# Full attention on one core: value matmuls in two column halves, rows turned by one transpose, a lead of twelve units

## What was changed

Each value matmul of 512 query columns becomes two of 256. The first halves of the four heads stand ahead of the third score of a block, the second halves behind the fourth; in the second block of a query half both stand ahead of the third. The maxima are laid out by head and then by query tile, so that one transpose of 48 rows replaces four of 12, and ScalarE copies 48 partitions x 128 instead of 12 x 512. The lead goes from 13 units to 12.

```diff
-    LEAD = KT + 5
+    LEAD = KT + 4
...
-                high, mid, low = (max_parts[:, c, :, :, k] for k in range(MROWS))
+                high, mid, low = (max_parts[:, c, :, k, :] for k in range(MROWS))
...
-                nc.scalar.activation(max_rows[:, c, :], ps_score[TURN % BANKS][0:GH * MROWS, 0:CH // 2].bitcast(BF16),
+                nc.scalar.activation(max_rows[:, c, :], ps_score[TURN % BANKS][0:TURNED, 0:P // 2].bitcast(BF16),
                                      ACT.Copy).then_inc(bank_read, 1)
...
-                for q in range(QT):
-                    mm = nc.tensor.transpose(
-                        ps_score[TURN % BANKS][0:GH * MROWS, 0:CH // 2].bitcast(BF16)[:, q * P:(q + 1) * P],
-                        max_parts[:, c, q].rearrange("p h k -> p (h k)"), t["identity_bf"][:, :])
-                mm.then_inc(bank_ready, 1)
+                nc.tensor.transpose(ps_score[TURN % BANKS][0:TURNED, 0:P // 2].bitcast(BF16),
+                                    max_parts[:, c].rearrange("p a k n -> p (a k n)"), t["identity_bf"][:, :]
+                                    ).then_inc(bank_ready, 1)
...
-            def values(g, j, n, final=False):
+            def values(g, j, n, half, final=False):
                 c, k = divmod(n, KT)
-                pe.wait_ge(bank_read, used(g, *slot_at(n, GH - 1, final)))
-                if k == 0:
+                cols = slice(half * CH // 2, (half + 1) * CH // 2)
+                if half == 0:
+                    pe.wait_ge(bank_read, used(g, *slot_at(n, GH - 1, final)))
+                if half == 0 and k == 0:
                     pe.wait_ge(out_kept, 2 * g + (c + 1))
                 for h in range(GH):
-                    mm = nc.tensor.matmul(ps_out[32 * h:32 * h + VW, :], t["v_slots"][:, j, k, h, :],
-                                          probs[:, n % RING, h], start=(k == 0), stop=(k == KT - 1))
-                mm.then_inc(values_done, 1)
+                    mm = nc.tensor.matmul(ps_out[32 * h:32 * h + VW, cols], t["v_slots"][:, j, k, h, :],
+                                          probs[:, n % RING, h, cols], start=(k == 0 and half == 0),
+                                          stop=(k == KT - 1 and half == 1))
+                if half:
+                    mm.then_inc(values_done, 1)
...
+                    def weigh(n, half):
+                        if n >= LAG:
+                            values(g, j, n - LAG, half, final)
+                        elif not (first and j == 0):
+                            values(g - 1, (j - 1) % NG, BLOCKS + n - LAG, half)
+
                     for n in range(BLOCKS):
+                        late = n % KT != LAG - 1
...
                             if i == VALUES_AT:
-                                if n >= LAG:
-                                    values(g, j, n - LAG, final)
-                                elif not (first and j == 0):
-                                    values(g - 1, (j - 1) % NG, BLOCKS + n - LAG)
+                                weigh(n, 0)
+                                if not late:
+                                    weigh(n, 1)
                             scores(g, j, n, i, final, first and j == 0)
                             next(ahead, None)
+                        if late:
+                            weigh(n, 1)
```

More of the change, by code:

```diff
@@ L62 @@
 LOW_CREDIT = 4
+TURNED = GH * MROWS * TPC
 OUT_INC = 16
@@ L512, in place_rows @@
                 for h in range(GH):
-                    at = HALF * (h % 2) + SROWS
+                    at, own = HALF * (h % 2) + SROWS, MROWS * TPC * h
                     sp.dma_start(t["q_stack"][at:at + MROWS, 2 * j + h // 2, c * CH:(c + 1) * CH],
-                                 max_rows[MROWS * h:MROWS * (h + 1), c, :]).then_inc(rows_placed[c], 16)
+                                 max_rows[own:own + MROWS * TPC, c, :]).then_inc(rows_placed[c], 16)
             def place_out(b, g, j, c):
@@ L688, in first_pass @@
                             dve.wait_ge(parts_ready, 2 * g + (c - 1))
-                        nc.vector.tensor_reduce(row_max[:, c, q, h:h + 1],
+                        nc.vector.tensor_reduce(row_max[:, c, h, q:q + 1],
                                                 ps_max[k % 2][:, :, :].rearrange("p a k -> p (a k)"),
@@ L803, in _ @@
             for n in range(BLOCKS - LAG, BLOCKS):
-                values(NG * B - 1, NG - 1, n, True)
+                for half in range(2):
+                    values(NG * B - 1, NG - 1, n, half, True)
 def after(engine, sem, count):
@@ L1705, in build @@
             sb("v_slots", [P, NG, TPB, GH, VW], scope=first)
[L1706 to L1710, removed]
+            sb("row_max", [P, 2, GH, TPC], scope=first)
+            sb("max_rest", [P, 2, GH, TPC], scope=first)
+            sb("zeros", [P, GH, TPC], scope=first)
+            sb("max_parts", [P, 2, GH, MROWS, TPC], BF16, scope=first)
+            sb("max_rows", [TURNED, 2, P], BF16, scope=first)
             with ExitStack() as parts:
```

## The computation

```python
q = proj(Wq, bq); k = proj(Wk, bk); v = proj(Wv, bv)      # (4, 16, 1024, 8)
scores = jnp.einsum('bhqd,bhkd->bhqk', q, k) * scale
attn = jax.nn.softmax(scores, axis=-1)
ctx = jnp.einsum('bhqk,bhkd->bhqd', attn, v)
return ctx.transpose(0, 2, 1, 3).reshape(bs, seq_len, HIDDEN) @ Wo + bo
```

## Baseline

| what | value |
|---|---|
| median of 3 runs | 1521.23 us (1520.12 to 1525.25) |
| the profiled execution | 1522.96 us, its span 1520.8 us |
| first row-maximum reduce starts | 76.12 us |
| last value matmul starts | 735.6 us |
| busy in 100 to 740 us | PE 608.56, DVE 580.09, ACT 559.93, POOL 70.28 us |
| granted TensorE clock in 100 to 740 us | 0.99 of full speed |
| idle DVE before `row_max` reduces, whole span | 25.0 us, of which 20.2 us ended by `ps_max` matmuls |

### Its profile

The page is one execution under the profiler, slowest core; times in us unless marked ns, Lnnn a source line. Parts: engine busy times, 40 slices in busy tenths (PEclk is TensorE's granted clock), DMA queues, the critical chain, the costliest instruction groups (busy, mean ns, idle before and its releaser), DMA issues.

```text
span 1520.8 us, 28798 instructions
## 1 busy us (share of the span) xinstructions
PE 1404.1 (92%) x10974; PEld 598.5 (39%) x10974; DVE 1199.7 (79%) x1426; ACT 1115.2 (73%) x1956; POOL 562.7 (37%) x487
## 2 busy tenths in 40 slices
PE   6689999999999999998768999999999999999986
PEld 3312222222222222222135555555555555555552
DVE  3599999999999999994167777777777877777763
ACT  3618888888888888888536776667776667677753
POOL 3300001031100110001067665666666666766630
PEclk9959999999999999999789999999999999999998
DMA  3941311111111111110111111011111111111001
GB/s 87 245 159 65 95 31 47 37 50 47 36 36 54 50 36 36 33 29 23 52 29 36 34 32 29 23 36 30 36 30 36 29 31 28 34 32 37 22 9 55
DMA packets 51474, 71.32 MB, mean 47 GB/s; under 512 B 10467, under 2 KB 22925, under 8 KB 51213
## 3 DMA queue, kind: packets, MB, share of 16 engines
q1 hardware_dynamic: 51341, 69.50, 17.2%
HBM read 24.52 MB, written 23.33 MB: 31 GB/s over the span
## 4 chain that ended last, share of the span: by engine, by line
PE 40%; ACT 5%; issue 2%; DVE 2%; POOL 1%; DMA 0%; ACTq 0%; DVEq 0%; POOLq 0%
PE ps_qk L1032 7%; PE ps_turn L1084 4%; PE ps_turn L1046 4%; PE ps_sim L1098 4%; PE ps_b L1129 4%; PE ps_a L1205 3%; PE ps_turn L1021 2%; PE ps_sim L1068 2%; PE ps_turn L1112 2%; ACT q_t L1330 1%; ACT v_aug L1303 1%; PE ps_a L1155 1%; PE ps_b L1136 1%; PE ps_b L1163 1%; PE ps_sim L1061 1%
## 5 line engine op out<-in xcount | busy, mean ns | idle before, releaser
L689 DVE TENSOR_REDUCE row_max<-ps_max 128x1 f32<-128x1024 f32 x512 | 603.2, 1220 | 25.0 <-PE ps_max L724 20.2
L661 ACT ACTIVATE probs<-ps_score 128x512 f32<-128x512 f32 x1024 | 528.8, 603 | 76.0 <-PE ps_score L751 75.6
L724 PE MATMUL ps_max<-k_stack,q_stack 48*128 48x512 bf16 x1024 | 352.1, 399 | 12.3 <-PEq L141 7.8
L751 PE MATMUL ps_score<-q_stack,k_stack 51*128 51x512 bf16 x1024 | 310.4, 385 | 24.5 <-ACT probs L661 23.8
L765 PE MATMUL ps_out<-probs,v_slots 128*16 128x512 f32 x2048 | 272.6, 599 | 0.0
L1638 POOL TENSOR_TENSOR turned<-unit,table 128x1024 f32<-128x1024 f32 x64 | 151.0, 2360 | 251.9 <-DVE unit L1483 251.9
L751 PEld LDWEIGHTS ps_score<-q_stack,k_stack 51*128 51x128 bf16 x1024 | 76.7, 94 | 349.7 <-ACT probs L661 317.4
L571 POOL TENSOR_TENSOR max_parts<-zeros,row_max 128x16 bf16<-128x16 f32 x32 | 7.4, 231 | 549.7 <-DVE row_max L689 549.7
L1642 POOL TENSOR_TENSOR turn_sin<-unit,table 128x512 f32<-128x512 f32 x128 | 160.3, 1275 | 0.0
L1646 POOL TENSOR_TENSOR turned<-turned,turn_sin 128x1024 f32<-128x1024 f32 x64 | 151.3, 2364 | 5.0
L1032 PE MATMUL ps_qk<-wqkv,shifted 128*128 128x512 f32 x256 | 122.6, 602 | 4.2 <-DVE unit L1483 4.2
(11 more groups left out here) (172 smaller groups left out, 2063.4 us busy)
## 6 DMA issues: line engine op xcount, KB each, us to landing
v_mix<-v_aug SPq DMA_DIRECT2D x128, 130.0 KB, 2.3
part_rows<-qk_parts SPq DMA_DIRECT2D x48, 256.0 KB, 6.1
head_rows<-head_out SPq DMA_DIRECT2D x32, 256.0 KB, 2.6
q_stack<-part_rows SPq DMA_DIRECT2D x32, 192.0 KB, 4.2
k_stack<-part_rows SPq DMA_DIRECT2D x32, 192.0 KB, 5.1
x_tok<-in_L_attn_x_dram SPq DMA_DIRECT2D x8, 256.0 KB, 3.2
q_stack<-max_rows SPq DMA_DIRECT2D x128, 3.0 KB
xa<-head_rows SPq DMA_DIRECT2D x4, 512.0 KB, 4.9
```

The costliest lines, as they stand in the source:

```text
L661: nc.scalar.activation(probs[:, n % RING, h], ps_score[slot % BANKS][:, :], ACT.Exp, scale=ATT_SCALE).then_inc(bank_read, 1)
L689: nc.vector.tensor_reduce(row_max[:, c, q, h:h + 1], ps_max[k % 2][:, :, :].rearrange("p a k -> p (a k)"), AX.X, ALU.max).then_inc(max_tak ...
L724: mm = nc.tensor.matmul(ps_max[k % 2][:, half, :], t["q_stack"][rows, 2 * j + pair, q * P:(q + 1) * P], t["k_stack"][rows, 2 * j + pair, h ...
L751: nc.tensor.matmul(ps_score[slot % BANKS][:, :], t["k_stack"][rows, 2 * j + pair, k * P:(k + 1) * P], t["q_stack"][rows, 2 * j + pair, c * ...
```

## Measured

Faster: a run takes 3.0% less time than it did.

The kernel takes 1476.11 us after the change (median, 1474.32 to 1480.44) against 1522.39 us before it: 0.970 of the time, with a 95% interval of 0.9675 to 0.9725, or 46 us less. That is beyond the low end of the forecast range (1493 to 1512 us). The profiled execution took 1474.32 us, its span is 1472.2 us.

What follows compares the result with a forecast made beforehand. VectorE and a ScalarE-TensorE loop were taken to share the limit, VectorE alone afterwards. Idle time of 18.6 us plus 5 us after the last reduce, 23.6 us, less about 1 us, gave 1499 us, between 1493 and 1512 us.

Steps and rivals of the forecast that it cites:

- the loop: Between ScalarE and TensorE, 2.38 us per block before; splitting the value matmuls was to bring it to about 2.15 us.
- what a half costs: On TensorE, half of a block's value matmuls was to take about 0.56 us, with 0.13 us of the 0.98 us as switching.
- the feared slow case: If a half is mostly fixed cost: at 0.75 us nothing is won, at 0.85 us about 1577 us; slower 0.09.
- the forecast 2.0 us: TensorE's work per block after the split, including four score and maximum pairs of some 0.22 us.
- ScalarE's idle time: Waiting of 0.32 us per block after four exponentials taking 2.06 us; was to nearly vanish with the split.
- VectorE alone sets the pace: After the change, VectorE's reduces at 2.376 us a block bound the kernel; 31 half groups times 0.60 us idle gives 18.6 us.
- the tail and the lead: After the last reduce, 13 blocks at 2.38 us become 12 at about 2.15 us: 5 us less.
- the turn: One transpose of 48 rows was to cut ScalarE's copy of the turned rows from 0.57 to about 0.27 us.
- The wait for GpSimd: Turns come one block closer to their maxima and may wait for GpSimd; about 1 us set aside.

## Review

### Why the prediction was wrong

**The main cause of the outcome.** Moving half of each block's value matmuls (the values, in short) behind the fourth score breaks a loop in which ScalarE and TensorE waited for each other. Two waits of the loop, in the trace before:

```profile
401.06 2.06 ACT L661 ACTIVATE probs<-ps_score 128x512 f32<-128x512 f32 x4 [0.32 <-PE ps_score L751]
401.08 0.38 PE L751 MATMUL ps_score<-q_stack,k_stack 51*128 51x512 bf16 x1
...
401.71 0.09 PEld L751 LDWEIGHTS ps_score<-q_stack,k_stack 51*128 51x128 bf16 x1 [0.28 <-ACT probs L661]
```

Of the three banks, a score needs the bank of the third score before it. The score at 401.71 us therefore waits for the exponential that started at 401.06 us, and comes 0.63 us after the score at 401.08 us, where two scores with their maximum matmuls otherwise start 0.22 us apart: 0.41 us of waiting. (A maximum matmul between the two waits for VectorE, but only until 401.35 us, so that wait does not end last.) The values stand behind it in program order; they start at 402.03 us and hold TensorE for 0.98 us. Only then comes the score for which ScalarE waits 0.32 us, and its exponential starts at 403.44 us, 2.38 us after the first.

With half of the values in the place where TensorE waited for the bank, the 0.41 us go: two scores then start 0.22 us apart throughout an ordinary block. The second place costs 0.12 us for a second piece (2 x 0.55 us instead of 0.98 us) and 0.09 us more between its score and its values (0.31 us instead of 0.22 us). That gives 2.38 - 0.41 + 0.12 + 0.09 = 2.18 us; an ordinary block takes 2.19 us after the change, and a half group (eight blocks) 18.21 us instead of 19.60 us.

With the halves alone, and the old turn and lead, the kernel took 1479.06 us, 42.9 us less than before. With both halves ahead of the third score it took 1521.12 us, so it is the place that counts.

**Right: the loop, and what a half costs; in part by luck.** The forecast of 0.56 us a half met 0.55 us, and the feared slow case of 0.75 us a half did not come. The loop of about 2.15 us met 2.19 us, but its terms did not: four exponentials in a row start 0.487 us apart, so ScalarE needs 1.95 us and not 2.06 us, and TensorE's block takes 2.19 us and not the forecast 2.0 us. ScalarE's idle time did not nearly vanish either: some 0.2 us per block are left, hidden by rows that overlap.

**Wrong: "VectorE alone sets the pace".** This is the step that failed. The forecast took 2.376 us of VectorE time per block from a row of ten reduces in 11.88 us without a gap, held it for a floor, and so gave the halves only the gaps that the profile calls idle: 0.60 us per half group, 18.6 us in all, and 1499 us as the time. From the first to the last reduce the gain was 41.2 us (626.7 to 585.5 us). VectorE had been waiting inside that row. Cut off behind two, three and four reduces, such a row in the timeline before reads:

```profile
416.15 2.36 DVE L689 TENSOR_REDUCE row_max<-ps_max 128x1 f32<-128x1024 f32 x2 [0.38 <-PE ps_max L724]
...
416.15 3.60 DVE L689 TENSOR_REDUCE row_max<-ps_max 128x1 f32<-128x1024 f32 x3 [0.38 <-PE ps_max L724]
...
416.15 4.74 DVE L689 TENSOR_REDUCE row_max<-ps_max 128x1 f32<-128x1024 f32 x4 [0.38 <-PE ps_max L724]
```

The second reduce ends 1.24 us before the third, the third 1.14 us before the fourth. A reduce's row lasts about 1.22 us, but the next one can start 1.14 us after it, while the row is still open. A wait of up to 0.08 us is covered by that overlap, and one of 0.10 us shows as a gap too small to part the rows. Every second reduce waited in this way. Where VectorE is fed in time, after the change, ten reduces take 11.39 us and 128 stand in one row:

```profile
405.01 11.39 DVE L690 TENSOR_REDUCE row_max<-ps_max 128x1 f32<-128x1024 f32 x10
...
292.17 145.94 DVE L690 TENSOR_REDUCE row_max<-ps_max 128x1 f32<-128x1024 f32 x128 [0.21 <-PE ps_max L725]
```

The ten start (11.39 - 1.21) / 9 = 1.131 us apart, the 128 on average (145.94 - 1.21) / 127 = 1.140 us. VectorE's own time for a half group is therefore 16 x 1.131 = 18.1 us, not 19.0 us, and of the 19.60 us before it waited 1.5 us, of which the profile's rows call 0.60 us idle.

The Trainium skill (Perfetto Trace Analysis, "DVE / Act Engine Instruction") says that the reported window of such an instruction runs from the start of its execution to the acknowledgement of its write, and that the next may begin to fetch before that. The trace agrees: rows of 1.21 us start 1.131 us apart.

The trace before also held the proof that the loop did not need VectorE for its 2.38 us. After the last reduce, at 702.81 us, neither reduces nor maximum matmuls ran, and ScalarE's blocks kept their pitch:

```profile
724.51 2.06 ACT L661 ACTIVATE probs<-ps_score 128x512 f32<-128x512 f32 x4 [0.31 <-PE ps_score L751]
726.89 2.06 ACT L661 ACTIVATE probs<-ps_score 128x512 f32<-128x512 f32 x4 [0.31 <-PE ps_score L751]
729.26 2.06 ACT L661 ACTIVATE probs<-ps_score 128x512 f32<-128x512 f32 x4 [0.31 <-PE ps_score L751]
```

After the change VectorE comes close to the limit (18.1 of 18.21 us) but does not set it: with reduces over half of the columns, 0.69 us instead of 1.21 us, the half group stayed at 18.21 us.

**Partly right: the tail and the lead.** The forecast gave 5 us to the blocks after the last reduce. From the last reduce to the last value matmul it was 32.8 us before (702.81 to 735.6) and 28.5 us after (659.67 to 688.19): 4.3 us.

**Of no weight: the turn.** The copy of the turned rows shrank as forecast, from 0.57 to 0.26 us. But with the new turn and lead alone the kernel took 1518.70 us, 3.2 us less, and the turn's block went from 2.74 to 2.71 us only: ScalarE waited for the next score instead. With the halves, eight blocks take 18.20 us with the old copy and 18.21 us with the new one. The wait for GpSimd, for which the forecast set aside 1 us, cost nothing that shows: the transpose now starts 0.23 us after GpSimd's last part, where the old one started 2.90 us after it, and the half group does not change with that margin.

**What sets the pace after the change, and what is open.** TensorE's block of 2.19 us is two times 0.55 us for a half, 0.22 us from score to score (403.01 to 403.23 us) and 0.31 us from the second score to the next half (403.23 to 403.54 us). The 0.31 us are no wait for a bank: the second half has no wait in its code, and before the change the values stood 0.32 us behind the last score too (401.71 to 402.03 us). So in an ordinary block TensorE's own work is what takes 2.19 us. The forecast's 2.0 us gave each of four pairs of score and maximum matmul 0.22 us and missed 0.09 us twice. This is read from the trace; no run took those 0.09 us away, and what in TensorE takes them is open. Nor was it tried to keep the matmuls 512 columns wide and put two heads in each place.

### What to carry to other kernels

A seamless row of instructions is not yet an engine at its limit: compare the start-to-start distance in it with the shortest distance that the same instruction reaches anywhere, and look for a stretch in which the supposed limit is absent and the pitch stays. Where an engine works in program order and feeds another through a few buffers, a long group of matmuls stalls the consumer for what the buffers do not cover; cut the group and spread the pieces between the producing matmuls, and expect nothing from cutting it in place. A copy that is made shorter gains only if its engine does not then wait for something else: here ScalarE's copy lost 0.30 us and its wait grew by 0.28 us.

### What the runs showed of the hardware

Rows of VectorE and ScalarE are longer than the distance at which their instructions repeat: a reduce of 128x1024 fp32 shows 1.21 us and repeats every 1.131 us, an exponential of 128x512 shows 0.60 us and four in a row repeat every 0.487 us.

Halving the columns of the value matmuls cost nothing where they stood together: sixteen fp32 matmuls of 128x256 in the trace held TensorE for 0.98 us, as did eight of 128x512. In two places they held it for 1.10 us. The Trainium skill (Perfetto Trace Analysis, "Matmuls") says that larger matmuls are more efficient than smaller ones, when possible; at these sizes this case measured no difference in one place, and the smaller ones, put apart, made the kernel 43 us faster.
